# Row scores in pairs behind every second projection unit of the route stage, and an earlier load of their parts

**Profile.** The page is one execution under the profiler, slowest core; times in us unless marked ns, Lnnn a source line. Parts: engine busy times, 40 slices in busy tenths (PEclk is TensorE's granted clock), DMA queues, the critical chain, the costliest instruction groups (busy, mean ns, idle before and its releaser), DMA issues. The chain is left out here.

```text
span 3951.9 us, 63904 instructions
## 1 busy us (share of the span) xinstructions
PE 3737.8 (95%) x23714; PEld 1465.5 (37%) x23714; DVE 3153.9 (80%) x5433; ACT 2786.9 (71%) x3257; POOL 1549.6 (39%) x2057
## 2 busy tenths in 40 slices
PE   7997999999999999999999999999999979899999
PEld 5664222222222222222222222222222246588888
DVE  6766899999989999998999899899989533345444
ACT  3342888888888888888888888888888956522221
POOL 2330353244325334432632443263244357763330
PEclk9998999999999999999999999999999989899999
DMA  8765110111011011101101110111102069742220
GB/s 273 269 254 192 54 44 28 47 44 39 28 50 51 28 44 42 43 28 49 52 28 44 35 51 28 49 46 34 44 23 98 33 224 322 238 125 83 78 86 22
DMA packets 224553, 330.85 MB, mean 84 GB/s; under 512 B 29281, under 2 KB 165092, under 8 KB 219636
## 3 DMA queue, kind: packets, MB, share of 16 engines
q1 hardware_dynamic: 205812, 276.40, 21.4%
q0 software_dynamic: 18432, 50.36, 3.8%
HBM read 169.27 MB, written 156.34 MB: 82 GB/s over the span
## 5 line engine op out<-in xcount | busy, mean ns | idle before, releaser
L1734 DVE TENSOR_REDUCE first_rows<-psum 128x1 f32<-128x512 f32 x4000 | 2509.3, 684 | 180.4 <-PE psum L185 164.8
L1579 ACT ACTIVATE arena<-psum,exp_scale 128x1024 f32<-128x1024 f32 x2048 | 2159.8, 1111 | 280.3 <-PE psum L1439 274.6
L1455 PE MATMUL psum<-arena 128*32 128x512 f32 x8200 | 1112.4, 615 | 1.2 <-ACT arena L1579 0.6
L1619 POOL TENSOR_TENSOR arena<-arena 128x16 f32<-128x16 f32 x129 | 376.9, 2922 | 1511.4 <-ACT arena L1545 1511.4
L185 PE MATMUL psum<-arena 48*128 48x512 f16 x2048 | 653.6, 393 | 51.4 <-DVE first_rows L1734 22.8
L185 PE MATMUL psum<-first_rows 48*128 48x512 f16 x2048 | 631.7, 387 | 36.7 <-ACT arena L1539 7.7
L185 PEld LDWEIGHTS psum<-arena 48*128 48x128 f16 x2048 | 158.0, 93 | 869.4 <-DVE first_rows L1734 716.5
L185 PEld LDWEIGHTS psum<-first_rows 48*128 48x128 f16 x2048 | 156.8, 92 | 845.9 <-DVE first_rows L1734 715.3
L1439 PE MATMUL psum<-arena 50*128 50x512 f16 x2048 | 447.8, 384 | 11.6 <-ACT arena L1579 8.5
L1439 PE MATMUL psum<-first_rows 50*128 50x512 f16 x2048 | 445.5, 384 | 6.9 <-DMA first_rows<-arena 3.0
L1136 ACT ACTIVATE mix_arena<-psum,mix_arena 128x1024 f32<-128x1024 f32 x64 | 71.4, 1115 | 327.0 <-DVE mix_arena L1156 327.0
(11 more groups left out here) (186 smaller groups left out, 3947.2 us busy)
## 6 DMA issues: line engine op xcount, KB each, us to landing
scratch_split<-route_arena SPq DMA_DIRECT2D x64, 512.0 KB, 3.2
scratch_sorted_x<-route_arena SPq DMA_DIRECT2D x60, 512.0 KB, 4.4
scratch_sorted_y<-leaf_arena SPq DMA_DIRECT2D x60, 512.0 KB, 4.1
first_rows<-scratch_split SPq DMA_DIRECT2D x384, 64.0 KB, 2.2
arena<-scratch_split SPq DMA_DIRECT2D x384, 64.0 KB, 2.2
leaf_arena<-scratch_sorted_x SPq DMA_DIRECT2D x44, 512.0 KB, 6.0
leaf_start<-in_leafw SPq DMA_DIRECT2D x2, 5128.0 KB, 16.8
arena<-in_x SPq DMA_DIRECT2D x18, 512.0 KB, 5.0
```

The source lines that it names most:

```text
L1455: last = nc.tensor.matmul(value_bank[32 * j:32 * j + 32, :], vaug[:, batch % 2, kt, 2 * pair + j % 2, :], prob[:, step % 2, j, :], start=k ...
L1579: nc.scalar.activation(prob[:, step % 2, 2 * h:2 * h + 2, :], score[:, 2 * h:2 * h + 2, :], ACT.Exp, scale=exp_scale[:, s % 2, s // 2:s // ...
L1619: nc.gpsimd.tensor_tensor(linv[:, c], total, minus_one, ALU.pow).then_inc(ochain, 1)
L1734: nc.vector.tensor_reduce(halfmax[:, odd, 2 * m + h, qt, c:c + 1], aux_bank[bank], AX.X, ALU.max).then_inc(bank_used[bank], 1)
```

**Old kernel.**

| what | value |
|---|---|
| median of 3 runs | 3946.68 us (3946.19 to 3948.74) |
| profiled execution: time, span | 3953.66 us, 3951.9 us |
| mean granted TensorE clock | 0.978 |
| TensorE busy, 200 to 220 and 220 to 240 us | 19.27 and 20.00 us |
| VectorE busy, same | 14.30 and 14.11 us |
| ScalarE busy, same | 10.78 and 6.51 us |
| mean share of the DMA engines, same | 0.77 and 0.60 |
| TensorE busy, granted clock, 80 to 100 us | 15.46 us, 0.83 |
| starts of a unit's matmuls, one to the next | 0.23 us |
| TensorE idle ahead of 90.17 us, until VectorE's low part (L624) | 3.80 us |
| SyncE's queue, nothing issued | 41.7 to 51.0 us |

**Task.**

```python
def _layernorm(x): ...                      # x: 8 x 1024 x 256, float32
xn = _layernorm(x)
# attention: 16 heads, each with two maps of 16 dimensions
Q = (xn @ Wq); K = (xn @ Wk); V = (xn @ Wv)
A1 = einsum('bhqd,bhkd->bhqk', Q1, K1) * scaling
A2 = einsum('bhqd,bhkd->bhqk', Q2, K2) * scaling
attn = softmax(A1) - lamb * softmax(A2)
out_a = layernorm(einsum('bhqk,bhkd->bhqd', attn, V) @ Wo) * gamma + beta
# three fast-feedforward nets (q, k, v): a tree of 15 nodes picks one of 16 leaves
# per token, each leaf a two-layer net; then one attention over their outputs
out_f = softmax(q @ k.T / 16) @ v
return x + out_a + out_f
```

**Change tried.** The row scores that stood one behind each of the last 8 Q/K units of a batch now stand two behind every second of them. Their number and order are the same. The 24 loads of their parts are issued by SyncE behind the fourth stored pair of batch 0; before, they came behind the eighth.

```diff
         if kind == "qk":
-            return [("row", b, first + u - QK_UNITS // 2)]
+            return [("row", b, first + u - 1 - QK_UNITS // 2 + n) for n in range(2)] if u % 2 else []
         return [("row", b, first + QK_UNITS // 2 + 2 * u + n) for n in range(2)]
...
                     if pair(b, u) < FILLS:
                         fill(pair(b, u))
-                if b == 0:
-
-                    for n in range(2):
-                        sp.wait_ge(parts_out[n], 16)
-                    for n in range(rows.SLOTS):
-                        for a in range(2):
-                            load_parts(nc.sync, scratch, rows.parts[:, n], n, a, rows.slot_in[n])
+                    if pair(b, u) == 3:
+
+                        for m in range(2):
+                            sp.wait_ge(parts_out[m], 16)
+                        for m in range(rows.SLOTS):
+                            for side in range(2):
+                                load_parts(nc.sync, scratch, rows.parts[:, m], m, side, rows.slot_in[m])
```

**Outcome.** Change in run time: -0.37%.

The kernel with the change took 3937.12 us (median of 12 runs, 3927.25 to 3941.31), the kernel before, run beside it, 3951.64 us (12 runs, 3940.86 to 3959.43). The ratio is 0.9963, 95% interval 0.9955 to 0.9972: about 14.6 us less, between 11 and 18. The profiled execution took 3935.01 us, span 3933.2 us, granted clock 0.981.

The account below looks back on a forecast made before the run. It took TensorE to bound the route stage in batches 1 to 6. Pairing 12 us, less 1 us for bank waits, plus 5.5 us for the earlier load made 16.5 us less: 3930 us, range 3924 to 3939.

Parts of the forecast that it names:

- Both causes that I named: In the route stage: pairing row scores, 12 us less, and issuing the part loads earlier, 5 to 6 us less.
- The main cause: Route stage, 4 places in each of 6 batches: a pair costs 0.55 us in place of 1.06, 12 us less.
- The term that was mis-sized: Route stage: 1 us taken off the gain for bank waits behind the turns.
- The sum of VectorE's work in the forecast: Route stage, two units: low parts 0.67 us, row maxima 0.60, moments 0.17 each; 2.9 us, under the new 3.3.
- The rival that I gave for slower: Route stage: ScalarE, low part, two maxima must end before the next units; pair 4.2 us, not 3.8; 3956 us; slower 0.02.
- The earlier load: Batch 1: loads behind batch 0's fourth pair remove TensorE's 3.80 us stand and 2 us of lower clock; gain 5 to 6 us.
- 12 - 1 + 5.5: Route stage: 12 us from pairing, less 1 us for bank waits, plus 5.5 us from the earlier load; 16.5 us.

**Why the prediction was right.**

The change brought 14.6 us (ratio 0.9963, interval 0.9955 to 0.9972; 3937.12 us against 3951.64 us). I had forecast 3930 us, 16.5 us under the 3946.68 us of the runs then at hand, with a range of 3924 to 3939. The kernel before was itself 5 us slower beside the change than in those runs, so it is 14.6 us that stands against the 16.5. Both causes that I named were found, each with the change's other part undone. Between the node scores of batch 1 and those of batch 7 the pairs alone took 8.8 us off and the earlier load alone 6.2, together 15.0, and the whole change 15.1. The times of the whole kernel can't show this sum: the pairs alone brought 14 us (8 to 20), as much as both, and the earlier load alone 5 us (0 to 10).

**The main cause: a pair of row scores costs TensorE's stream hardly more than one.** Two projection units with their scores took 3.80 us before and 3.28 us after. I had said 0.55 us for a pair in place of 1.06; from the new spacing it is 3.28 - 12 x 0.23 = 0.52 us. With the pairs alone batches 2 to 6 got 1.5 us shorter each and batch 1, where the wait for the stored pairs stayed, 1.1. I argued it from the V units, where two scores already stood together, and put it down to the different partition halves. That is half of it: with both scores of a pair on the same half, two units took 3.53 us. So of the 0.52 us saved 0.25 come from the two scores running side by side, and the other 0.27 are put down to the stream changing to row scores and back once instead of twice. The Trainium skill ("TensorE: Matmul & The Clock Gate", Part 3, The mechanism) states that matmuls at different tile positions of the array, in steps of 32 rows, overlap. The trace agrees for these scores of 48 rows: two took 0.39 us on different halves and 0.60 us on one.

**The term that was mis-sized: 1 us for bank waits.** It is about 3 us: TensorE's rows have 1.3 and 1.4 us of such waits in the six batches, and 24 x 0.52 less the 9.1 us found leaves 3.4. The projection units behind the turns got 1.8 us shorter in a batch and not 2.1, since the third of them waits 0.22 us for the bank of the first; and the V units got 0.3 us longer, since the second waits 0.23 us for a maximum of the last pair. I had looked at the start only, where VectorE is still at the turned units, and not at the end, where its low part and two maxima run into the V units. So the pairing brought 9.1 us by the marks of the batches and not 11. The sum of VectorE's work in the forecast has 0.60 us for a maximum, where the row it names shows 0.68; two in a row took 1.28 us, and the sum stays under 3.3 us either way. The rival that I gave for slower, that the chain of low part and maxima would hold up every pair, is what happens with scores in fours: 1.2 us of waits at each four, a granted clock of 0.50 for some 3 us behind one of the two fours of a batch, 44.6 us a batch against 40.8, and the kernel took 3954.66 us. With pairs the chain is short enough but for these two places.

**The earlier load: right in size, incomplete in its reason.** I had said 5 to 6 us; batch 1 got 6.0 us shorter (48.26 to 42.24 us with the earlier load alone), of which 3.8 are TensorE's wait and 2.2 the matmuls behind it at the lower clock: from 90.17 to 94.97 us the granted clock was 0.50, and a unit's matmuls started 0.43 us apart in place of 0.23. I put the wait down to the 13.67 us in which the loads hold SyncE's queue. That isn't sufficient. With the loads left in place and the load of x moved behind the stored pairs, the wait was gone too (batch 1 in 42.3 us); with the loads put behind the sixth stored pair of batch 0 instead of the fourth it was back whole (46.8 us). SyncE works through its queue in order, and after the part loads stood another hold, the load of x, which waits until the normalised rows have landed (6.0 us in the kernel before, up to 9.1 us in the other traces). The first pair of batch 1 was stored at 81.2 us or later where TensorE waited, and at 76.3 us or sooner where it didn't. The Trainium skill ("DMA: Bandwidth & Descriptors", Issuing engines are not separate DMA queues) says that issuing from several engines saves only the sequencer's time, usually small beside the transfer itself. Here one load of 64 KB held SyncE for 0.57 us and took 2.3 us to land, but the 24 in a row held it for 13.67 us, and that sum was one of the two holds. No run issued them from another engine.

**The sum.** Forecast 12 - 1 + 5.5; by the marks in the traces 9.1 + 6.0 = 15.1 us, and 14.6 us (11 to 18) by the runs. The bank waits, sized 2 us too small, are the difference in the traces, with 0.5 us the other way on the load. The rest is smaller than what the runs of one kernel differ by (3940.86 to 3959.43 us for the kernel before).

**What to carry to other kernels.**

A short matmul set between long ones of another shape costs more than its length: read the distance from start to start with and without it (here 1.91 against 1.38 us), group such matmuls, and put those on different partition halves next to each other, until the ring of banks takes back what grouping gives. For an in-order DMA queue, write down what time the first store of the tight stretch is issued at and list every hold ahead of it, waits for landings too; removing one of two holds, or half of the other, removed the whole wait, and ending the loads 7 us sooner moved nothing when postponed stores came in between and the other hold grew. In a kernel whose runs spread by 0.4 to 0.5%, marks in the trace that bracket the changed stretch show 2 us where the total time doesn't.

**What the runs showed of the hardware.**

TensorE's clock moves stretches whose instructions didn't change. Between the node scores of the last batch and the first exponential the same work took 68.6 to 70.3 us in seven of the ten traces, 74.3 us with half of the loads moved, 74.6 us with the scores in fours, and 75.0 us with the pairs one unit sooner. The windows of TensorE (start:end, length, busy us and matmuls, granted clock, DMA share, GB/s) show why. The pairs one unit sooner:

```profile
340.00:345.00 5.00, 4.88 (x14) 0.70 0.56 210
345.00:350.00 5.00, 5.00 (x13) 0.50 0.00 0
```

and the kernel after at the same place:

```profile
340.00:345.00 5.00, 5.00 (x21) 1.00 0.26 96
345.00:350.00 5.00, 5.00 (x23) 1.00 0.00 0
```

Just before, TensorE had stood 0.83 us (0.84 us in the kernel after) and then ran short matmuls; in one execution the clock went to the lower of its two levels (1.2 of 2.4 GHz) within 3 us, in the other it stayed. That costs some 6 us, as much as the whole effect of the earlier load, and it is why the time of the first exponential alone would have misled in three of the experiments. In the kernel before the clock fell at this place too, but only from 354 to 358 us, which is the 1.7 us by which this stretch differs from the kernel after. Why it fell in some of the executions and not in others stays open. Waits inside a batch show the same: the 3.80 us in batch 1 of the kernel before were followed by matmuls at a granted clock of 0.50, and so were the waits of 0.99 and 0.22 us at one four of scores in each batch, but not the same waits at the other four. The attention stage, with no change in it, took 2774.8 us from its first exponential to its last in the profile before and 2767.5 us after, and what follows it 782.7 and 787.4 us.
